# Finishing each group's output inside the expert stage instead of after it

## The chip, the cores and the metric

The kernel runs on one core of a Trainium2 chip. The metric is the device time of one execution in microseconds (us), taken as the median over runs. The engines are TensorE (PE in the views; PEld is its weight load), VectorE (DVE), ScalarE (ACT), GpSimd (POOL) and SyncE (SP), which here only issues transfers. Each engine runs its own list of instructions in order and waits on semaphores for the others.

## The reference

Four layers follow each other on a tensor of 8 sequences of 512 tokens with 128 features, in float32: a state-space scan, two layers of local attention with a gated feed-forward part, a mixing layer with a triangular product of two small networks, and a layer with attention over the 8 sequences and a mixture of experts. The parts that the change touches are the end of the last layer and the product that closes the program:

```
z = h + experts(layernorm(h))        # 8 experts, the best 2 of each token weighted by softmax
out = x1 + s_out * silu(z)           # what the change moves
```

Here `s_out` is the output of the mixing layer and `x1` the residual stream ahead of it; both are in SBUF, complete, before the expert stage has come far. In the program's names `z` is kept in the slot of the attention's keys (columns 128 to 255 of `qkv`).

## The kernel before

The 4096 tokens lie as tiles of 128 (the partitions) by 128 features. The last stage handles them by position block m (4 of them, MT) and by half h of the sequences (4 sequences each, HALF): group g = 2m + h, eight groups, each of four tiles, so 128x512 elements. Groups 0 and 1 are written out, groups 2 to 5 are a loop of two turns on every engine, groups 6 and 7 are written out.

In each group PE's `group` (L2277) runs ten expert steps e: at step e the two up-products of expert e (L2290, four matmuls in the trace), and the down-products of expert e - 2 (L2299, 16 matmuls). The up-products of experts 0, 1 and 2 thus come ahead of the down-products of expert 0. ACT's `group` (L1215) applies Gelu to each up-product (L1227); VectorE's `group` (L1776) adds each expert's tiles, weighted by the gates, to `e_acc` (L1786, four tiles an expert, one semaphore step after the fourth).

The same lists hold the work of the groups ahead, at fixed expert steps (STEP = 1; in group 0 FIRST_STEP = 5):

- PE: `turn_att` (L2200 to L2205, transposes of the next group's attention rows) at step 2, `project_att` (L2210) at step 3, `turn_e_z` (L2216) at step 5, `route` (L2222) at step 6.
- ACT: `copy_att` (L1171) at step 2, `copy_e_z` (L1175) at step 5, and at step 6 the two softmax exponentials, `attention_exp` (L1163) of block m + 1 and `router_exp` (L1167) of group g + 1. Exp and Gelu need different function tables, which ACT loads in between.
- VectorE: the attention sums of block m + 1 (L1625 to L1655; `attention_out` at step 7), the norm of the next group (L1665 to L1679) and, after the last expert, `router_gates` (L1690 to L1711) of the next group, whose result the first L1786 of that group needs.
- GpSimd's `group` (L905): `stage` of the next group (L836: the copy L840 that `turn_att` waits for, and the sum L844), the attention's products (L827), `e_rstd_of` (L848, L850), the weighted values (L834), and last `store` (L852, copy L855), which waits for the group's last addition and puts `e_acc` into the slot of `qkv`. So `stage` for the group after next comes right behind `store`.

Group 6 has no attention work ahead (`pos` is false), group 7 has nothing ahead (`ahead` is false). When all groups are through, all engines meet (`meet(..., 6)`, L322), and a tail runs over the four blocks m: ACT's Silu in place on 128x1024 (L1252), VectorE's product with `s_out` into `fin` (L1851) and sum with `x1` into `fo` (L1853), both double-buffered, and SP's store of 512 KB (L627). The third block waits until the first store has freed its buffer (L1848).

```
for m in range(MT):
    v = qkv[:, m, :, P:2 * P]
    act.activation(v, v, ACT.Silu).then_inc(z_silu_done.sem, 1)
```

Of the kernel before, what the change touches and what calls it, by code (L numbers as in the profile page):

```python
# [22 lines left out]
ALU = mybir.AluOpType  # L23
ACT = mybir.ActivationFunctionType
# [51 lines left out]
def build(nc, I, out):  # L76
    with ExitStack() as ctx:
# [229 lines left out]
        equal = wT[:, 0, 0:MT * EXP * EXP].rearrange("p (m a b) -> p m a b", m=MT, a=EXP)  # L307

        cut = Cut(second_end)
        fin = cut(2, NB, P)  # L310
        fo = cut(2, NB, P)

# [225 lines left out]
        def batch(a, b):  # L540

            return a[:, bass.ds(b * SEQ, SEQ)]

        QUARTERS = 4

        def quarter(a, i):
# [6 lines left out]
        def _(sp):  # L553
# [65 lines left out]
                sp.dma_start(xn1.rearrange("p (b m d) -> p b m d", b=NB, m=MT)[:, b], x_view[:, b]).then_inc(x_reloaded, 16)  # L619
            for dst, src in second_list:  # L620
                sp.dma_start(dst, src).then_inc(second_weights_loaded, 16)
            for nth in range(5, 7):
                meet(sp, "sp", nth)
            out_v = out.rearrange("b (m p) d -> p m b d", p=P)
            for m in range(MT):
                sp.wait_ge(z_final_done.sem, z_final_done.at(m, 1))
                sp.dma_start(out_v[:, m], fo[:, m % 2]).then_inc(z_stored[m % 2], 16)  # L627
            for s in z_stored:
                sp.wait_ge(s, 16 * MT // 2)


        @block.gpsimd
        def _(pool):
# [268 lines left out]
            l1_turn(NB - 2, True, True, False, 2)  # L902
            l1_turn(NB - 1, True, False, False, 1)

            def group(m, h, ahead, pos, first=False):  # L905
                g = m * 2 + h
                if first:
                    products_pv(0, 1, (HALF, HALF + 1))
                    rstd(NB, -2, mid_aggr_done, mid_var_done, mid_rstd_done)
                    products_pv(0, 1, (HALF + 2, HALF + 3))  # L910
                    rstd(NB, -1, mid_aggr_done, mid_var_done, mid_rstd_done)
                if ahead:
                    stage(g + 1, m if h == 0 else m + 1, 1 - h)
                if pos:
                    products_qk(m + 1, h)
                if ahead:
                    e_rstd_of(g + 1)
                if pos:
                    products_pv(m + 1, h, range(h * HALF, (h + 1) * HALF))
                store(g, m, h)  # L920

            group(0, 0, True, True, True)
            group(0, 1, True, True)
# [2 lines left out]
                group(m, 1, True, True)  # L926
            group(MT - 1, 0, True, False)
            group(MT - 1, 1, False, False)
            meet(pool, "pool", 6)


        @block.scalar
        def _(act):
# [235 lines left out]
            def copy_att(g):  # L1169
                act.wait_ge(e_att_turned.sem, e_att_turned.at(g, 1))  # L1170
                act.activation(e_attT, bank[0][:, :], ACT.Copy).then_inc(e_attT_copied.sem, 1)  # L1171

            def copy_e_z(g, h):
                act.wait_ge(e_z_turned.sem, e_z_turned.at(g, 1))
                act.activation(e_zT[:, h], bank[0][:, :], ACT.Copy).then_inc(e_zT_copied.sem, 1)  # L1175
# [39 lines left out]
            def group(m, h, ahead, pos, first=False):  # L1215
                g = m * 2 + h
                step = FIRST_STEP if first else STEP
                for e in range(EXP):
                    if first and e == TAIL_E:
                        tail_mlp()  # L1220
                    for f in range(2):
                        n = 2 * e + f
                        act.wait_ge(e_up_filled.sem, e_up_filled.at(g, up_index(n, first) + 1))
                        if f == 0:

                            act.wait_ge(e_y_filled.sem, e_y_filled.at(g, e - 1))
                        act.activation(e_hid[:, e % 2, f], bank[2 + n % 4][:, :], ACT.Gelu, bias=up_bias[:, 3 * KT + n:3 * KT + n + 1]).then_inc(e_gelu_done.sem, 1)  # L1227
                    if first and e == 5:
                        act.wait_ge(z2_turned.sem, z2_turned.at(NB, 0))
                        act.activation(z2T, bank[1][:, :], ACT.Copy).then_inc(z2T_copied.sem, 1)  # L1230
                    if ahead:
                        if e == step + 1:
                            copy_att(g + 1)
                        if e == min(step + 4, EXP - 1):
                            copy_e_z(g + 1, 1 - h)
                        if e == min(step + 5, EXP - 1):
                            if pos:
                                attention_exp(m + 1, h)
                            router_exp(g + 1)

            group(0, 0, True, True, True)
            group(0, 1, True, True)
# [2 lines left out]
                group(m, 1, True, True)  # L1245
            group(MT - 1, 0, True, False)
            group(MT - 1, 1, False, False)
            meet(act, "act", 6)

            for m in range(MT):  # L1250
                v = qkv[:, m, :, P:2 * P]
                act.activation(v, v, ACT.Silu).then_inc(z_silu_done.sem, 1)  # L1252


        @block.vector
        def _(dve):
# [519 lines left out]
            def group(m, h, ahead, pos, first=False):  # L1776
# [4 lines left out]
                for e in range(EXP):  # L1781
                    dve.wait_ge(e_y_filled.sem, e_y_filled.at(g, e + 1))
                    if e:
                        dve.wait_ge(e_y_added.sem, e_y_added.at(g, e))
                    for i in range(MT):
                        ins = dve.scalar_tensor_tensor(out=e_acc[:, h, i], in0=bank[6 + e % 2][:, i * P:(i + 1) * P], scalar=gates[:, h, i, e:e + 1], in1=e_acc[:, h, i],  # L1786
                                                       op0=ALU.mult, op1=ALU.add)
                    ins.then_inc(e_y_added.sem, 1)
                    if first:
                        if e == 0:  # L1790
                            make_x_mid(NB)
                        if e == 1:
                            norm_x_mid(NB)
                            score_sum(0, 1)
                            sum_pv(0, 1, (HALF, HALF + 1))
                        if e == 2:
                            sum_pv(0, 1, (HALF + 2, HALF + 3))
                            attention_out(0, 1)
                        if e == step:
                            project_att(g + 1, 1 - h)  # L1800
                            sum_qk(m + 1, h, own[0:2])
                            e_normed(g + 1, 1 - h)
                        if e == step + 1:
                            finish(NB)
                            sum_qk(m + 1, h, own[2:4])
                            score_max(m + 1, h)
                        if e == step + 2:
                            router_logits(g + 1)
                            score_sum(m + 1, h)
                            sum_pv(m + 1, h, own)  # L1810
                            attention_out(m + 1, h)
                            router_gates(g + 1, 1 - h)
                    else:
                        if pos and e == step - 1:
                            sum_qk(m + 1, h, own[0:1])
                        if ahead and e == step:
                            project_att(g + 1, 1 - h)
                        if pos and e == step:
                            sum_qk(m + 1, h, own[1:2])
                        if ahead and e == step + 1:  # L1820
                            e_normed(g + 1, 1 - h)
                        if pos and e == step + 1:
                            sum_qk(m + 1, h, own[2:4])
                            score_max(m + 1, h)
                        if ahead and e == step + 3:
                            router_logits(g + 1)
                        if pos and e == step + 4:
                            score_sum(m + 1, h)
                        if pos and e == step + 5:
                            sum_pv(m + 1, h, own)  # L1830
                        if pos and e == EXP - 1:
                            attention_out(m + 1, h)
                        if ahead and e == (EXP - 1 if pos else step + 5):
                            router_gates(g + 1, 1 - h)
# [5 lines left out]
                group(m, 1, True, True)  # L1840
            group(MT - 1, 0, True, False)
            group(MT - 1, 1, False, False)
            meet(dve, "dve", 6)

            for m in range(MT):
                dve.wait_ge(z_silu_done.sem, m + 1)
                if m >= 2:
                    dve.wait_ge(z_stored[m % 2], 16 * (m // 2))  # L1848
                so = s_out.rearrange("p (s m c) -> p m s c", s=NB, m=MT)[:, m]
                xo = x1.rearrange("p (s m c) -> p m s c", s=NB, m=MT)[:, m]  # L1850
                dve.tensor_tensor(fin[:, m % 2], so, qkv[:, m, :, P:2 * P], ALU.mult).then_inc(z_product_done.sem, 1)  # L1851
                dve.wait_ge(z_product_done.sem, z_product_done.at(m, 1))
                dve.tensor_tensor(fo[:, m % 2], fin[:, m % 2], xo, ALU.add).then_inc(z_final_done.sem, 1)  # L1853


        @block.tensor
        def _(pe):
# [464 lines left out]
                group(m, 1, True)  # L2322
            group(MT - 1, 0, True)
            group(MT - 1, 1, False)
            meet(pe, "pe", 6)


def rotary_tables():
# [34 lines left out]
```

## Time and profile before

| What | Value |
|---|---|
| Median of 3 runs | 1579.92 us (1578.38 to 1580.11) |
| The profiled execution | 1582.34 us |
| Its span, first to last instruction | 1580.6 us |
| Mean granted clock of TensorE, share of full speed | 0.964 |
| Busy share of the span: PE, DVE, POOL, ACT | 92%, 78%, 61%, 56% |
| Expert stage, about | 1290 to 1563 us |
| PE busy in 1375 to 1563 us | 178.98 of 188 us |

The span is what the views are measured in; the time of the execution has 1.7 us more around it. The busy shares are averages over stages with different limits. The views used are the chain that ended last, the timelines of the engines (instructions in order, merged where alike, with the idle time ahead of them and what ended it), the list of transfers, and stretches with the granted clock. Start times count from the first instruction.

### The profile page before, as it was taken

Reading aid. Unit: us, or ns where it says so; the run is one execution under the profiler, and the core shown is the slowest. Engines: PE = TensorE matmul, PEld = TensorE weight load, DVE = VectorE, ACT = ScalarE, POOL = GpSimd, SP = SyncE. Lnnn points to the kernel's source line nnn. Section 1 sums busy time; section 2 is a strip of 40 time slices with the busy share of each in tenths; the row PEclk is TensorE's granted clock in tenths of the full one; section 3 lists DMA queues with packets and bytes.
Section 4 is the critical chain, followed back from the end, with each engine's and each line's share of the span. In section 5 each row is a group of like instructions: output and inputs, shape, how many; then the busy total and the mean of one; then the engine's idle time right before and its main releaser. Section 6 shows DMA issues by size and latency. Waiting matters only on the chain. (4 is left out here: it accounts for less than half of the span.)

```text
span 1580.6 us, 31856 instructions
## 1 busy us (share of the span) xinstructions
PE 1458.2 (92%) x10076; PEld 904.4 (57%) x10076; DVE 1236.5 (78%) x2719; ACT 887.1 (56%) x2111; POOL 966.6 (61%) x1021
## 2 busy tenths in 40 slices
PE   4799999999979699999999979899999998899995
PEld 2366666666634256666666644455556566676764
DVE  5699999999946389999999966556666778888864
ACT  3678777787722277877778742323333444344443
POOL 5699999999811379999999931124323454443510
PEclk9899999999979799999999989989999999999998
DMA  5011110110110010111111041000000000000001
GB/s 146 14 25 25 30 29 21 30 23 18 24 55 0 20 32 22 31 23 23 23 30 30 21 120 49 0 1 1 0 0 0 0 1 1 1 1 0 0 1 53
DMA packets 35676, 36.52 MB, mean 23 GB/s; under 512 B 6207, under 2 KB 25750, under 8 KB 35606
## 3 DMA queue, kind: packets, MB, share of 16 engines
q1 hardware_dynamic: 35524, 35.62, 8.9%
q8 instruction: 37, 0.61, 0.2%
q14 instruction: 33, 0.27, 0.1%
q10 hardware_dynamic: 82, 0.02, 0.0%
HBM read 14.66 MB, written 2.10 MB: 11 GB/s over the span
## 5 line engine op out<-in xcount | busy, mean ns | idle before, releaser
L1060 ACT ACTIVATE scratch<-bank,big,scratch 128x128 f32<-128x128 f32 x512 | 229.8, 462 | 35.7 <-DVE big L1409 35.7
L680 POOL TENSOR_TENSOR scratch<-scratch,pow_half 128x8 f32<-128x8 f32 x128 | 212.1, 1657 | 11.6 <-POOL scratch L676 2.0
L982 ACT ACTIVATE scratch<-bank 128x512 f32<-128x512 f32 x192 | 114.9, 599 | 123.3 <-PE bank L1898 103.8
L765 POOL TENSOR_TENSOR big<-big 128x512 f32 (+1 forms) x128 | 163.9, 1281 | 8.5 <-DVE big L1427 8.2
L1227 ACT ACTIVATE scratch<-bank,scratch 128x512 f32<-128x512 f32 x128 | 82.0, 685 | 136.9 <-PE bank L2299 115.4
L1420 DVE TENSOR_TENSOR_SCAN big<-big,bank 128x512 f32<-128x512 f32 x128 | 155.5, 1215 | 2.3
L1893 PE MATMUL bank<-scratch 128*128 128x512 f32 x256 | 141.1, 635 | 15.3 <-DMA scratch<-in_L_ffn_w 8.6
L2299 PEld LDWEIGHTS bank<-scratch 128*128 128x128 f32 x1024 | 124.1, 194 | 29.8 <-issue 23.4
L1956 PE MATMUL bank<-big,scratch 128*128 (+1 forms) x256 | 132.7, 601 | 0.0
L2044 PE MATMUL bank<-big,scratch 128*128 (+1 forms) x256 | 131.2, 595 | 0.0
L2299 PE MATMUL bank<-scratch 128*128 128x128 f32 x1024 | 125.4, 278 | 5.1 <-DVE rot_raw L1786 3.2
L2290 PE MATMUL bank<-scratch 128*128 128x512 f32 x256 | 121.4, 607 | 3.5 <-ACT scratch L1227 2.2
L1413 DVE SCALAR_TENSOR_TENSOR bank<-bank,scratch,big 128x512 f32<-128x512 f32 x128 | 96.5, 754 | 29.1 <-PE bank L1956 29.1
L1786 DVE SCALAR_TENSOR_TENSOR rot_raw<-bank,scratch,rot_raw 128x128 f32<-128x128 f32 x256 | 71.4, 342 | 46.8 <-PE bank L2299 45.4
L1060 ACT ACTIVATION_READ_ACCUMULATOR scratch<-bank,big,scratch 128x1 f32 x512 | 106.5, 208 | 0.0
L1907 PEld LDWEIGHTS bank<-ident,scratch 128*128 128x128 f32 x512 | 62.8, 143 | 75.2 <-issue 33.3
L1291 DVE TENSOR_REDUCE scratch<-scratch 128x8 f32<-128x512 f32 x128 | 87.0, 680 | 17.3 <-ACT scratch L971 16.0
L1427 DVE SCALAR_TENSOR_TENSOR big<-bank,scratch,big 128x512 f32<-128x512 f32 x128 | 96.1, 751 | 2.4
L1407 DVE TENSOR_REDUCE bank<-bank 128x4 f32<-128x512 f32 x128 | 88.7, 693 | 10.2 <-PE bank L2038 5.4
L805 POOL TENSOR_SCALAR scratch<-scratch 128x4 f32<-128x4 f32 x32 | 6.2, 193 | 139.0 <-DVE scratch L1559 138.4
L971 ACT ACTIVATE scratch<-bank 128x512 f32<-128x512 f32 x128 | 76.8, 601 | 25.3 <-PE bank L1893 25.3
L1143 ACT ACTIVATE scratch<-bank,scratch 128x512 f32<-128x512 f32 x92 | 63.2, 687 | 48.5 <-PE bank L2162 48.5
(252 smaller groups left out, 3447.2 us busy)
## 6 DMA issues: line engine op xcount, KB each, us to landing
scratch<-scratch SPq DMA_DIRECT2D x112, 128.0 KB, 2.3
big<-in_L_attn_x SPq DMA_DIRECT2D x16, 256.0 KB, 4.5
scratch<-in_L_attn_W SPq DMA_DIRECT2D x4, 512.0 KB
scratch<-big SPq DMA_DIRECT2D x16, 128.0 KB, 2.2
out<-scratch SPq DMA_DIRECT2D x4, 512.0 KB, 3.2
scratch<-big SPq DMA_DIRECT2D x16, 127.8 KB, 2.3
scratch<-in_L_ffn_wqkv SPq DMA_DIRECT2D x2, 768.0 KB
scratch<-in_L_attn_h_w SPq DMA_DIRECT2D x4, 256.0 KB
```

Source lines behind the costliest of these rows:

```text
L680: pool.tensor_tensor(rnorm[:, m % 2, h8], sumsq_c[:, h8], pow_half[:, 0:HEADS], ALU.pow).then_inc(rnorm_done.sem, 1)
L765: pool.tensor_tensor(batch(y_all, b), batch(y_all, b), ch[:, s % 2], ALU.add).then_inc(y_added.sem, 1)
L982: ins = act.activation(out_ap, in_ap, ACT.Copy)
L1060: ins = act.activation(probs[:, eo, r], bank[4 + eo][:, r * KEYS:(r + 1) * KEYS], ACT.Exp, scale=rnorm[:, m % 2, HEADS + h:HEADS + h + 1], ...
L1413: dve.scalar_tensor_tensor(out=bank[6][:, :], in0=bank[6][:, :], scalar=abc[:, 1, s:s + 1], in1=batch(u_all, b), op0=ALU.add, op1=ALU.mult ...
L1420: dve.tensor_tensor_scan(hs, abar[:, s % 2], bank[6][:, :], 0.0, ALU.mult, ALU.add).then_inc(scan_done.sem, 1)
L1427: dve.scalar_tensor_tensor(out=ch[:, s % 2], in0=bank[7][:, :], scalar=abc[:, 2, s:s + 1], in1=hs, op0=ALU.add, op1=ALU.mult).then_inc(sca ...
L1893: pe.matmul(bank[w][:, :], hpad[:, WIN + t * P:WIN + (t + 1) * P], wqkv[:, w], start=True, stop=True).then_inc(proj_filled.sem, 1)
L1956: pe.matmul(bank[6][:, :], wbc[:, 0, s % NSH], xt0[:, at], start=True, stop=True).then_inc(scan_b_filled.sem, 1)
L2044: pe.matmul(bank[7][:, :], wbc[:, 1, s], batch(xt0, b), start=True, stop=True).then_inc(scan_c_filled.sem, 1)
L2290: pe.matmul(bank[2 + n % 4][:, :], m_up[:, e, f * P:(f + 1) * P], e_zT[:, h], start=True, stop=True).then_inc(e_up_filled.sem, 1)
L2299: ins = pe.matmul(bank[6 + x % 2][:, i * P:(i + 1) * P], e_hid[:, x % 2, f, i * P:(i + 1) * P], m_dn[:, x, f], start=(f == 0), stop=(f == 1))
```

## The change

Silu, product and sum are done per group. ACT applies Silu to the group before in the middle of a group (`z_silu(g - 1)` behind `router_exp` at step 6; for group 6 at step 1 of group 7). GpSimd multiplies and adds in place in the slot of `qkv` (`finish_group(g - 1)` behind `store(g)`), and SP stores each group's 256 KB. The last group does not go through `store`: VectorE's last additions signal tile by tile, ACT writes Silu of each 128x128 tile straight from `e_acc` into the slot, after a Silu of one element, and VectorE multiplies and adds tile by tile. The meeting ahead of the tail and the buffers `fin` and `fo` go.

```diff
@@ sync engine
-            for nth in range(5, 7):
-                meet(sp, "sp", nth)
+            meet(sp, "sp", 5)
...
-            for m in range(MT):
-                sp.wait_ge(z_final_done.sem, z_final_done.at(m, 1))
-                sp.dma_start(out_v[:, m], fo[:, m % 2]).then_inc(z_stored[m % 2], 16)
+            for g in range(2 * MT):
+                m, h = g // 2, g % 2
+                sp.wait_ge(z_final_done.sem, z_final_done.at(g, 1))
+                sp.dma_start(out_v[:, m, h * HALF:(h + 1) * HALF], qkv[:, m, h * HALF:(h + 1) * HALF, P:2 * P]).then_inc(z_stored[g % 2], 16)
@@ GpSimd
+            def finish_group(g, m, h):
+                wait_alone(pool, z_silu_done.sem, z_silu_done.at(g, 1))
+                z = z_slot(m, h)
+                pool.tensor_tensor(z, z, of_group(s_out, m, h), ALU.mult).then_inc(z_product_done.sem, 1)
+                wait_alone(pool, z_product_done.sem, z_product_done.at(g, 1))
+                pool.tensor_tensor(z, z, of_group(x1, m, h), ALU.add).then_inc(z_final_done.sem, 1)
...
-                store(g, m, h)
+                if ahead:
+                    store(g, m, h)
+                if not first:
+                    finish_group(g - 1, m if h else m - 1, 1 - h)
...
-            meet(pool, "pool", 6)
@@ ScalarE
+            def z_silu(g, m, h):
+                act.wait_ge(e_stored.sem, e_stored.at(g, 1))
+                z = z_slot(m, h)
+                act.activation(z, z, ACT.Silu).then_inc(z_silu_done.sem, 1)
...
                             router_exp(g + 1)
+                            if not first:
+                                z_silu(g - 1, m if h else m - 1, 1 - h)
+                    elif e == 1:
+                        z_silu(g - 1, m, 0)
+                if not ahead:
+                    act.activation(pexp[:, 0, 0:1], pow_half[:, 0:1], ACT.Silu)
+                    for i in range(MT):
+                        act.wait_ge(e_y_added.sem, e_y_added.at(g, EXP + i))
+                        act.activation(z_slot(m, h, i, 1), e_acc[:, h, i:i + 1], ACT.Silu).then_inc(z_silu_done.sem, 1)
...
-            meet(act, "act", 6)
-            for m in range(MT):
-                v = qkv[:, m, :, P:2 * P]
-                act.activation(v, v, ACT.Silu).then_inc(z_silu_done.sem, 1)
@@ VectorE
-                    ins.then_inc(e_y_added.sem, 1)
+                        if not ahead and e == EXP - 1:
+                            ins.then_inc(e_y_added.sem, 1)
+                    if ahead or e < EXP - 1:
+                        ins.then_inc(e_y_added.sem, 1)
...
-            meet(dve, "dve", 6)
-            for m in range(MT):
...
+            n, g = MT - 1, 2 * MT - 1
+            dve.wait_ge(z_final_done.sem, z_final_done.at(g - 1, 1))
+            for i in range(HALF):
+                z = z_slot(n, 1, i, 1)
+                dve.wait_ge(z_silu_done.sem, z_silu_done.at(g, i + 1))
+                dve.tensor_tensor(z, z, of_group(s_out, n, 1, i, 1), ALU.mult).then_inc(z_product_done.sem, 1)
+            for i in range(HALF):
+                z = z_slot(n, 1, i, 1)
+                dve.wait_ge(z_product_done.sem, z_product_done.at(g, i + 1))
+                ins = dve.tensor_tensor(z, z, of_group(x1, n, 1, i, 1), ALU.add)
+            ins.then_inc(z_final_done.sem, 1)
@@ TensorE
-            meet(pe, "pe", 6)
```

`z_slot(m, h, lo, n)` is the view of n tiles of a group in the slot of `qkv`, `of_group(a, m, h, lo, n)` the same tiles of `s_out` or `x1`.

## Rows read from the trace of the kernel before

**Rows 1.** The chain that ended last: start, length, engine and line, all in us.
```profile
1562.30 0.53 DVE rot_raw L1786 x2
...
1563.84 1.28 ACT L1252
...
1565.13 1.06 ACT big L1252
...
1568.73 3.22 DMA out<-scratch
...
1575.70 1.23 DVE scratch L1853
```

**Rows 2.** The page's DMA issues: out<-in, queue, count, KB, us to landing.
```profile
scratch<-scratch SPq DMA_DIRECT2D x112, 128.0 KB, 2.3
...
out<-scratch SPq DMA_DIRECT2D x4, 512.0 KB, 3.2
```

**Rows 3.** Timeline of PE, 1333 to 1533 us: start, us, line, tile, [idle before <- releaser].
```profile
1333.88 1.98 PE L2290 MATMUL bank<-scratch 128*128 128x512 f32 x4 [2.19 <-ACT scratch L1227]
...
1347.45 3.75 PE L2299 MATMUL bank<-scratch 128*128 128x128 f32 x16 [3.25 <-DVE rot_raw L1786]
...
1376.58 0.65 PE L2204 MATMUL bank<-ident,scratch 128*128 128x128 f32 x4 [0.76 <-POOL scratch L840]
...
1407.47 0.60 PE L2204 MATMUL bank<-ident,scratch 128*128 128x128 f32 x4
...
1420.67 0.66 PE L2216 MATMUL bank<-ident,scratch 128*128 128x128 f32 x4 [1.19 <-DVE scratch L1679]
...
1441.76 0.90 PE L2204 MATMUL bank<-ident,scratch 128*128 128x128 f32 x4 [1.88 <-POOL scratch L840]
1442.46 3.37 PE L2290 MATMUL bank<-scratch 128*128 128x512 f32 x4
...
1508.48 0.66 PE L2204 MATMUL bank<-ident,scratch 128*128 128x128 f32 x4 [1.72 <-POOL scratch L840]
...
1531.57 2.05 PE L2299 MATMUL bank<-scratch 128*128 128x128 f32 x16 [0.91 <-ACT scratch L1227]
```

**Rows 4.** Timeline of POOL: a sum with nothing beside it, then group boundaries.
```profile
1238.93 1.27 POOL L883 TENSOR_TENSOR scratch<-big,scratch 128x512 f32<-128x512 f32 x1
...
1404.63 0.61 POOL L840 COPY scratch<-big 128x512 f32 x1
1405.20 1.44 POOL L844 TENSOR_TENSOR scratch<-big,scratch 128x512 f32<-128x512 f32 x1
...
1440.17 0.82 POOL L855 COPY big<-rot_raw 128x512 f32 x1 [5.50 <-DVE rot_raw L1786]
```

**Rows 5.** Timeline of ACT, expert steps 6 and 7 of group 3.
```profile
1426.15 1.28 ACT L1163 ACT_TABLE_LOAD   x1
1427.44 0.63 ACT L1163 ACTIVATE oT<-oT 128x512 f32<-128x512 f32 x1
...
1428.21 1.28 ACT L1227 ACT_TABLE_LOAD   x1
1429.51 1.26 ACT L1227 ACTIVATE scratch<-bank,scratch 128x512 f32<-128x512 f32 x2
```

**Rows 6.** Timeline of ACT, the same steps of group 6.
```profile
1527.16 0.23 ACT L1167 ACTIVATE scratch<-scratch 128x32 f32<-128x32 f32 x1
1528.96 1.28 ACT L1227 ACT_TABLE_LOAD   x1 [1.57 <-PE bank L2299]
```

**Rows 7.** Stretches: start:end, PE busy, PEld, DVE, ACT, POOL, granted clock, DMA, GB/s.
```profile
1347.00:1351.00 4.00, 3.54 (x17) 3.58 (x17) 3.71 (x15) 0.00 (x0) 0.00 (x0) 0.50 0.00 0
1442.00:1446.00 4.00, 4.00 (x12) 2.12 (x11) 3.67 (x6) 0.60 (x1) 4.00 (x5) 0.57 0.00 0
```

**Rows 8.** Timeline of DVE: the router's gates of groups 0 and 3.
```profile
1292.13 0.42 DVE L1703 TENSOR_TENSOR scratch<-scratch 128x256 f32<-128x256 f32 x1
...
1405.43 1.49 DVE L1703 TENSOR_TENSOR scratch<-scratch 128x256 f32<-128x256 f32 x1
```

More of the change, by code:

```diff
@@ L309, in build @@
         cut = Cut(second_end)
-        fin = cut(2, NB, P)
-        fo = cut(2, NB, P)
         x_loaded, rows_loaded, wud_loaded, tables_loaded, rows_zeroed = (sem(n) for n in ("x_loaded", "rows_loaded", "wud_loaded", "tables_loaded", "rows_zeroed"))
@@ L542, in batch, with z_slot, of_group @@
             return a[:, bass.ds(b * SEQ, SEQ)]
+        def z_slot(m, h, lo=0, n=None):
+            n = HALF if n is None else n
+            return qkv[:, bass.ds(m, 1), bass.ds(h * HALF + lo, n), P:2 * P].rearrange("p a s c -> p (a s) c")
+        def of_group(a, m, h, lo=0, n=None):
+            n = HALF if n is None else n
+            return a.rearrange("p (s m c) -> p m s c", s=NB, m=MT)[:, bass.ds(m, 1), bass.ds(h * HALF + lo, n)].rearrange("p a s c -> p (a s) c")
         QUARTERS = 4
@@ L621, in _ @@
                 sp.dma_start(dst, src).then_inc(second_weights_loaded, 16)
-            for nth in range(5, 7):
-                meet(sp, "sp", nth)
+            meet(sp, "sp", 5)
             out_v = out.rearrange("b (m p) d -> p m b d", p=P)
-            for m in range(MT):
-                sp.wait_ge(z_final_done.sem, z_final_done.at(m, 1))
-                sp.dma_start(out_v[:, m], fo[:, m % 2]).then_inc(z_stored[m % 2], 16)
+            for g in range(2 * MT):
+                m, h = g // 2, g % 2
+                sp.wait_ge(z_final_done.sem, z_final_done.at(g, 1))
+                sp.dma_start(out_v[:, m, h * HALF:(h + 1) * HALF], qkv[:, m, h * HALF:(h + 1) * HALF, P:2 * P]).then_inc(z_stored[g % 2], 16)
             for s in z_stored:
-                sp.wait_ge(s, 16 * MT // 2)
+                sp.wait_ge(s, 16 * MT)
         @block.gpsimd
@@ L1842, in _ @@
             group(MT - 1, 1, False, False)
-            meet(dve, "dve", 6)
-            for m in range(MT):
[L1846 to L1853, printed above, removed]
+            n, g = MT - 1, 2 * MT - 1
[9 more added lines that the diff above has]
+            ins.then_inc(z_final_done.sem, 1)
         @block.tensor
```

## The prediction

> **What bounds the kernel now.** I read the end of the chain of waits first, because the change empties the end. The last expert tile is added at 1562.83 us (1562.30 + 0.53), and what follows is serial: a meeting of all engines, ACT's table load of 1.28, the first Silu of 1.06, then VectorE's products and sums and the stores, until the last sum ends at 1576.93 and the span at 1580.6 [rows 1]. That tail is 17.8 us long and TensorE has no work in it. The listing of DMA issues gives the landing time of a store [rows 2].
>
> Second, TensorE's timeline over the eight groups of the expert stage, since the work taken out of the tail is put there. TensorE (PE) runs almost without a gap, so whatever holds it is paid in full, and whatever happens beside it is free. The reader is to see three kinds of gap [rows 3]. At the start of an even group the transposes of the next attention rows (L2204) wait for GpSimd's copy L840: 0.76 us in group 2, 1.88 in group 4, 1.72 in group 6. At the start of odd groups there is no such wait (1407.47, no idle). In odd groups the transposes L2216 wait 1.19 for VectorE (group 5 has the same, one row stands for both). And at the last products of groups 1 and 6, PE waits 0.91 for ACT's Gelu (the row of group 6 stands for both).
>
> Third, the timelines of GpSimd and ACT around those gaps [rows 4 to 6], to see what stands in line ahead of L840 and ahead of the last Gelu.
>
> **The change, part by part.** The sum is made against the profiled execution, 1582.34 us with a span of 1580.6; it lies 2.4 above the median of 1579.92, so I add the sum to the median.
>
> *The tail.* Removed: the meeting, the four wide Silus and their table load, seven of eight half-stages of VectorE, and all but the last store. What is left after the last tile: ACT's Silu of 128x128, VectorE's product of it, four sums and one store of 256 KB. ACT takes 0.23 for 32 columns [rows 6] and 0.63 for 512 [rows 5], so 0.31 for 128 (estimate). VectorE takes 0.42 for 256 columns [rows 8] and 1.23 for 1024 [rows 1], so 0.29 for 128. Thus 1562.83 + 0.31 + 0.29 + 4 x 0.29 = 1564.6. From the last sum to the end of the span it is now 3.67; landing takes 3.2 for 512 KB and 2.3 for 128 KB [rows 2], so 256 KB should save 0.6: the span ends at 1567.7. **Term: -12.9** (bounds -12.3, if the smaller store saves nothing, to -13.6, if the small sums overlap). The table load for the last Silus is issued by a one-element Silu right after the last Gelu, over 3 us ahead of the last tile, so it is hidden; uncovered it would cost 1.28.
>
> *GpSimd's product and sum.* They stand behind the group's own copy L855 and ahead of the next group's L840. L855 starts when the last expert has been added (1440.17, 0.82 long), and L840 follows it at once; in group 4 PE waits for exactly that L840 [rows 3, 4]. So in the even groups 2, 4 and 6 the whole pair goes on the path. No row of before shows this product; the nearest is the sum L844 of the same shape at the same place: 1.44 us there, and 1.27 for such a sum with nothing beside it [rows 4]. I take 1.44 twice and 0.1 for the wait between them: 3.0 (bounds 2.5, two at 1.27, and 3.4, when VectorE's two-input step of 0.42 [rows 8] goes in between). A gain is excluded, since PE already waits there. In the odd groups 3 and 5, L840 ends at 1405.24 and PE comes at 1407.47 [rows 3, 4]: 2.2 of slack, and the step below makes PE still later, so nothing is paid. Group 0 finishes nothing, group 1's pair is the one paid at the start of group 2, and group 7 stages nothing. **Term: 3 x 3.0 = +9.0** (7.6 to 10.2). Their stores go through the sync engine's queue, which has nothing else to do by then.
>
> *ACT's Silu.* It goes behind the softmax exponentials of expert step 6 and ahead of the last two Gelus. In group 3 ACT goes from Exp's load straight into Gelu's load, and the Gelus start 0.02 after it [rows 5]; the last expert's products follow those Gelus without slack. One more table load (1.28) and half a wide Silu (0.6, as the Exp of that size, 0.63) make the last products 1.9 later. At the ends of groups 1, 3 and 5 this is free: there PE waits for L840 right after, and that wait shrinks by as much. At the ends of groups 2 and 4 an odd group follows, whose wait of 1.2 for VectorE takes up part: 0.7 is left. In group 6 ACT is free at 1527.39 and idle until 1528.96 [rows 6]: load and Silu end at 1529.3, so 0.3. In group 7 the Silu of group 6 sits at expert step 1, where ACT runs well ahead (uncovered, a load more of 1.28). **Term: 2 x 0.7 + 0.3 = +1.7** (0, if Silu and Exp share one load, so that only 0.6 comes in; to 4, if the odd groups absorb nothing).
>
> *TensorE's clock.* The granted clock fell to 0.50 after PE had idled 3.25 us in group 1 and to 0.57 of the stretch after 1.88 in group 4, and it did not fall after 1.72 or 2.19 [rows 3, 7]; that is the step from 2.4 to 1.2 GHz. A fall makes four products take 3.37 instead of 1.98 and the transposes 0.90 instead of 0.65: about 1.7. The waits at L840 become 0.76 + 3.0 - 0.8 = 3.0 in group 2 (ACT's delay at the end of group 1 is only 0.8, as ACT idles there too), 1.88 + 3.0 - 1.9 = 3.0 in group 4 and 1.72 + 3.0 - 1.9 = 2.8 in group 6. By the nearest row, 3.25, all three fall; group 4 pays already. **Term: 2 x 1.7 = +3.4** (0, none new, to 6.8, when the new waits of 1.9 at the ends of groups 2 and 4 fall as well).
>
> *VectorE beside GpSimd.* The router's gates run while GpSimd works. The comparison L1703 takes 0.42 with GpSimd idle, and 1.49 when GpSimd's L844 (1405.20 to 1406.64) is under way: it ends just after that one [rows 4, 8]. The new pair is put into this stretch. In groups 2 to 6 four gate steps then wait for the pair, the copy and L844 in place of L844 and the attention products, one each, so the gates end about where they did in odd groups and some 1.5 later in even ones, where PE itself is 3.0 later. I cost it at nothing.
> The Trainium skill, "SBUF — State Buffer", section "SBUF: two separate sides", says that a VectorE instruction with two SBUF inputs and a GpSimd instruction lock each other out for the whole instruction; the rows agree. By that rule, were both new instructions to push the gates as a whole, the sum would be that of the second rival instead of mine.
>
> **Sum:** -12.9 + 9.0 + 1.7 + 3.4 = +1.2. On the median that is **1581.1 us**: no change. A measurement of this kernel can tell about 0.2% (3.2 us) from none, so "same" is 1576.8 to 1583.1.
>
> **The rivals.**
> *Faster: the pair is cheap and the clock holds.* If the pair takes 2.5 and no further fall comes, the sum is -12.9 + 7.6 + 1.7 = -3.6, 1576.3; with a load shared by Exp and Silu 1574.6. For it: a wait of 2.19 left the clock up. Against it: 3.25 did not, and the waits come to 3.0.
>
> *Slower: the gates become late in the odd groups.* PE's third products of a group wait for the first addition (L1786), which needs the gates. Group 1 shows it: 3.25 of idle on L1786 [rows 3]. If the pair pushes the gates by its whole 3.0 in groups 3 and 5, and PE is only 1.9 later, PE idles 1.1 more and the clock falls (1.7): 2 x 2.8 = 5.6 on top of +1.2, so 1586.7. It decides from the point where the last gate step ends over 1.9 later than now, counted from the group's start. For it: the lock-out in [rows 8]. Against it: one VectorE step gives way to one GpSimd instruction, not two.
>
> *The tail does not shrink as said*, because the one-element Silu does not bring the table early: +1.3, inside the range.
>
> **How the numbers follow.** My forecast 0.50, of which 0.05 lies above 1583.1 (falls of the clock at the ends of groups 2 and 4 too: 1584 to 1586); the faster rival 0.30; the late gates 0.20. So faster 0.30, same 0.45, slower 0.25. The range runs from between the two figures of the faster rival to the slower one: 1575 to 1587. The likeliest case alone spans 1577 to 1584.
>
> **What would show it.** After the change the last store should be issued some 2 us behind the last addition, with under 5 us from there to the end. L2204 should wait near 3 us for L840 in groups 2, 4 and 6 with a granted clock of one half behind it, and not at all in 3 and 5. ACT should load three tables in expert steps 6 and 7 of groups 2 to 5, and PE wait 1.9 there. L2216 should no longer wait 1.2 in groups 3 and 5. A wait for L1786 in groups 3 and 5 would speak for the slower rival. I am wrong if L840 does not come 3 us later behind the last addition, or if PE takes the delay up elsewhere in the even groups.

## The result and the profile after

The changed kernel takes 1575.99 us (median of 20 runs, 1572.11 to 1579.8) against 1578.65 for the kernel before (20 runs, 1575.69 to 1582.02). The ratio is 0.998, 95% interval 0.9972 to 0.9988: faster by 1.9 to 4.4 us, where no change (+1.2) was forecast. The profiled execution took 1574.39 us with a span of 1572.7, mean granted clock 0.970.

The end first. In the timeline of all engines the last four tiles run through additions (L1813), Silu (L1271), product (L1878) and sum (L1882) one behind the other, and the one store (L635) goes out at 1569.91. Against the chain of before [rows 1] the meeting, the wide steps and three stores are gone, and the load of Silu's table at 1564.91 lies beside the last products.

```profile
1564.91 1.28 ACT L1268 ACT_TABLE_LOAD   x1
...
1567.14 1.13 DVE L1813 SCALAR_TENSOR_TENSOR rot_raw<-bank,scratch,rot_raw 128x128 f32<-128x128 f32 x4 [0.66 <-PE bank L2329]
1567.53 1.08 ACT L1271 ACTIVATE big<-rot_raw 128x128 f32<-128x128 f32 x4 [1.12 <-DVE rot_raw L1813]
1568.18 0.89 DVE L1878 TENSOR_TENSOR big<-big 128x128 f32<-128x128 f32 x4
1568.99 0.89 DVE L1882 TENSOR_TENSOR big<-big 128x128 f32<-128x128 f32 x4
1569.91 0.38 SPq L635 DMA_DIRECT2D out<-big  x1
```

TensorE's timeline is where [rows 3] are answered. Line numbers have moved: L2234 is `turn_att`, L2246 `turn_e_z`, L2252 `route`, L2320 and L2329 the up- and down-products, L848 the stage copy, L1250 Gelu. The reader is to see three things. The wait for Gelu ahead of the last products of a group is now 1.83, where PE had none in groups 2 to 5. The waits for the stage copy in groups 2, 4 and 6 are 1.01, 1.30 and 1.26: not the 3.0 of the forecast. And behind the wait at 1432.93 the sixteen products take 2.94 and the twelve up-products 6.13, against 2.05 and 5.32 behind the same wait at 1400.15.

```profile
1376.14 0.65 PE L2234 MATMUL bank<-ident,scratch 128*128 128x128 f32 x4 [1.01 <-POOL scratch L848]
...
1400.15 2.05 PE L2329 MATMUL bank<-scratch 128*128 128x128 f32 x16 [1.83 <-ACT scratch L1250]
1402.03 5.32 PE L2320 MATMUL bank<-scratch 128*128 128x512 f32 x12
...
1408.97 0.60 PE L2234 MATMUL bank<-ident,scratch 128*128 128x128 f32 x4
...
1420.81 0.60 PE L2246 MATMUL bank<-ident,scratch 128*128 128x128 f32 x4
...
1424.75 0.96 PE L2252 MATMUL bank<-scratch 128*128 128x8 f32 x8
...
1432.93 2.94 PE L2329 MATMUL bank<-scratch 128*128 128x128 f32 x16 [1.83 <-ACT scratch L1250]
1435.66 6.13 PE L2320 MATMUL bank<-scratch 128*128 128x512 f32 x12
...
1444.87 0.65 PE L2234 MATMUL bank<-ident,scratch 128*128 128x128 f32 x4 [1.30 <-POOL scratch L848]
1445.36 1.88 PE L2320 MATMUL bank<-scratch 128*128 128x512 f32 x4
...
1513.54 0.66 PE L2234 MATMUL bank<-ident,scratch 128*128 128x128 f32 x4 [1.26 <-POOL scratch L848]
...
1537.02 2.05 PE L2329 MATMUL bank<-scratch 128*128 128x128 f32 x16 [1.30 <-ACT scratch L1250]
```

The stretches say why (columns as in [rows 7]): the granted clock is 0.50, one of two levels, behind the Gelu wait at the end of group 3, and 1.00 behind the wait for the stage copy in group 4, where before it had fallen to 0.57 over the stretch [rows 7].

```profile
1434.00:1436.00 2.00, 2.00 (x10) 2.00 (x10) 2.00 (x3) 0.00 (x0) 0.76 (x1) 0.50 0.00 0
1445.00:1449.00 4.00, 4.00 (x26) 3.04 (x27) 2.46 (x8) 0.60 (x1) 4.00 (x5) 1.00 0.22 63
```

GpSimd's timeline into group 4 answers [rows 4]: product L916, sum L918 and the pause between them put 2.95 between the start of L916 and that of the stage copy L848.

```profile
1440.21 0.82 POOL L863 COPY big<-rot_raw 128x512 f32 x1 [5.45 <-DVE rot_raw L1813]
1440.99 1.26 POOL L916 TENSOR_TENSOR big<-big  x1
1442.52 1.47 POOL L918 TENSOR_TENSOR big<-big  x1 [0.27 <-POOL big L916]
1443.94 0.80 POOL L848 COPY scratch<-big 128x512 f32 x1
```

The copy L863 at the head of these rows (L855 before) waits for VectorE, not for PE. VectorE's timeline shows that it works on the attention sums L1674 until 1438.92 and adds the last expert of the group (L1813) only then, although PE's last products of the group had ended at 1435.87. So L863 starts 15.46 behind `route` (1440.21 - 1424.75), against 15.51 before (1440.17 - 1424.66): neither the Gelu wait nor the fall of the clock behind it moves GpSimd. It is the same in groups 1 and 5 (15.37 and 15.47, against 15.42 and 15.51).

```profile
1435.43 3.49 DVE L1674 TENSOR_REDUCE oT<-scratch 128x128 f32<-128x896 f32 x2
1438.84 1.12 DVE L1813 SCALAR_TENSOR_TENSOR rot_raw<-bank,scratch,rot_raw 128x128 f32<-128x128 f32 x4
```

ACT's timeline answers [rows 5]: a load and the Silu L1194 have come in ahead of Gelu's load, 1.94 from the start of the one load to that of the other.

```profile
1428.07 0.21 ACT L1184 ACTIVATE scratch<-scratch 128x32 f32<-128x32 f32 x1
1428.30 1.28 ACT L1194 ACT_TABLE_LOAD   x1
1429.59 0.63 ACT L1194 ACTIVATE big<-big  x1
1430.24 1.28 ACT L1250 ACT_TABLE_LOAD   x1
1431.53 1.27 ACT L1250 ACTIVATE scratch<-bank,scratch 128x512 f32<-128x512 f32 x2
```

The expert stage was then cut at two fixed instructions, `route` (L2222 or L2252) and `turn_att` (L2204 or L2234), in each kernel's PE timeline, and differences of start times were added up by kind of group. For example, into group 4 after the change: 1444.87 - 1424.75 = 20.12. The pieces from `turn_e_z` to `route`, 3.9 to 4.0 each, are left out.

| us, summed over groups | before | before, second trace (e7) | changed | changed, second trace (e0) |
|---|---|---|---|---|
| route to the next transposes, into 2, 4, 6 | 51.03 | 51.00 | 60.00 | 60.01 |
| the same, into 3, 5 | 30.11 | 30.12 | 34.00 | 34.00 |
| transposes to `turn_e_z`, groups 2, 4, 6 | 37.38 | 37.38 | 35.68 | 35.68 |
| the same, groups 3, 5 | 26.41 | 26.42 | 23.68 | 23.68 |
| route of group 6 to the last addition | 38.50 | 38.50 | 38.89 | 38.89 |
| last addition to the end of the span | 17.78 | 17.80 | 4.43 | 4.37 |

From the first column to the third that is +8.97, +3.89, -1.70, -2.73, +0.39 and -13.35, in sum -4.5. The spans themselves differ by 7.9 (1580.6 to 1572.7); the other 3.4 lie ahead of the first instruction that the change touches or in group 1's wait for L1786 and the clock behind it, which changed code does not reach and which varies between traces of one kernel: `route` of group 1 starts at 1359.58 and 1355.07 in the two traces of before, at 1356.32 and 1358.17 in the two of the changed kernel.

### The profile page after: what moved, and what is told of

It reads as the page before. It is cut to its first block and busy times, and to the rows that moved or that the text cites. A ratio compares the mean times of both kernels' runs of the same rounds, so it can differ in the third digit from the quotient of the medians.

```text
span 1572.7 us, 31900 instructions
## 1 busy us (share of the span) xinstructions
PE 1458.3 (93%) x10076; PEld 904.3 (57%) x10076; DVE 1227.3 (78%) x2719; ACT 899.4 (57%) x2127; POOL 984.6 (63%) x1034
## 5 line engine op out<-in xcount | busy, mean ns | idle before, releaser
L1250 ACT ACTIVATE scratch<-bank,scratch 128x512 f32<-128x512 f32 x128 | 82.1, 685 | 133.3 <-PE bank L2329 106.9
L2329 PEld LDWEIGHTS bank<-scratch 128*128 128x128 f32 x1024 | 126.3, 197 | 38.4 <-issue 32.4
L2329 PE MATMUL bank<-scratch 128*128 128x128 f32 x1024 | 128.4, 282 | 13.7 <-ACT scratch L1250 10.4
L2320 PE MATMUL bank<-scratch 128*128 128x512 f32 x256 | 120.9, 605 | 3.5 <-ACT scratch L1250 2.2
L1813 DVE SCALAR_TENSOR_TENSOR rot_raw<-bank,scratch,rot_raw 128x128 f32<-128x128 f32 x256 | 71.5, 342 | 54.8 <-PE bank L2329 53.8
```

The costliest lines, as they stand in the source:

```text
L2320: pe.matmul(bank[2 + n % 4][:, :], m_up[:, e, f * P:(f + 1) * P], e_zT[:, h], start=True, stop=True).then_inc(e_up_filled.sem, 1)
L2329: ins = pe.matmul(bank[6 + x % 2][:, i * P:(i + 1) * P], e_hid[:, x % 2, f, i * P:(i + 1) * P], m_dn[:, x, f], start=(f == 0), stop=(f == 1))
```

## The experiments

**e0, the changed kernel again.** No edit.

> The changed kernel itself, as the yardstick for the other three on the same chip, and a second trace of it. Theory A (the terms of the sum hold, and only the clock's term was wrong: the clock falls in the 1.8 us wait for the last Gelu at the end of a group, where at the ends of groups 1, 3 and 5 the wait for GpSimd's copy hides its cost): 2 to 4 us faster than before; PE's waits for the stage copy in groups 2, 4 and 6 are about 1.2 where the clock fell in the wait ahead of it, and about 3.0 where it did not; the sum of that wait and of PE's work since the wait for Gelu is the same either way. Rival B (the clock has no part in it, GpSimd's pair simply costs less than 9 us): from expert 5's products of groups 1, 3 and 5 to the transposes of the next group takes under 2.5 us more than before, whatever the clock does.

1575.59 against 1579.56: ratio 0.9969 (0.9957 to 0.9981). (The ratio is not the quotient of the two medians, which is 0.9975.) The trace of this run is the fourth column of the table above. From `route` to the transposes of groups 2, 4 and 6 it takes 9.0 more than before, so rival B, under 2.5 each, is out. The clock fell behind the Gelu waits of groups 1, 3 and 5, as in the first trace, so the other case, a wait of 3.0 in one piece, did not show itself here.

**e1, the pair in GpSimd's idle time.**

```diff
                 if ahead:
                     e_rstd_of(g + 1)
+                if late:
+                    finish_group(g - 2, m - 1, h)
...
                 if ahead:
                     store(g, m, h)
-                if not first:
-                    finish_group(g - 1, m if h else m - 1, 1 - h)
+                else:
+                    finish_group(g - 1, m, 0)
```

The pair is now that of the group two before; `late` is false in groups 0 and 1, which have none, and the pair of group 6 stays at the end of group 7.

> The product and sum on GpSimd move from behind the group's copy to behind the next norm's power, where GpSimd idles 9 to 10 us for ACT's exponential, and so no longer stand ahead of the stage copy. Theory A: the three waits for the stage copy fall below 0.5 and 9 us of delay go; but ACT's delay of 1.8 at the end of each group is no longer hidden behind that wait, nor are the falls of the clock in it (1.7 each, some 3 of 5): 4 to 8 us faster than the changed kernel, 7 to 11 faster than before. Rival B: the pair costs less than 9 where it is: 3 us or less faster than the changed kernel.

1573.24, ratio 0.9953 (0.994 to 0.9966): 2.4 less than the changed kernel's median, short of the 4 to 8 expected, and in the span that rival B gave; but B's ground, a cheap pair, is out by e0. The waits for the stage copy did go: `route` to the transposes of groups 2, 4 and 6 takes 52.76 in place of 60.00. Most of what is lost again is a new wait, for VectorE's norm steps: the pieces from the transposes to `turn_e_z` take 4.6 more in sum over groups 2 to 6. A fall of the clock at the end of group 2, now on the path, adds 1.6 into group 3. The timelines of GpSimd, VectorE and PE in group 3 show the new wait: the pair starts right behind the power L858, and so beside the four steps L1708, which take 2.82.

```profile
1418.11 1.02 POOL L858 TENSOR_TENSOR scratch<-scratch,pow_half 128x4 f32<-128x4 f32 x1
1419.11 1.27 POOL L916 TENSOR_TENSOR big<-big  x1
1420.64 1.27 POOL L918 TENSOR_TENSOR big<-big  x1 [0.26 <-POOL big L916]
```

```profile
1419.43 2.82 DVE L1708 TENSOR_SCALAR scratch<-rot_raw,scratch 128x128 f32<-128x128 f32 x4
```

```profile
1422.30 0.66 PE L2248 MATMUL bank<-ident,scratch 128*128 128x128 f32 x4 [0.92 <-DVE scratch L1708]
```

**e2, a copy in place of Silu.** The Silu function of groups 0 to 6 is left out.

```diff
-                act.activation(z, z, ACT.Silu).then_inc(z_silu_done.sem, 1)
+                act.activation(z, z, ACT.Copy).then_inc(z_silu_done.sem, 1)
```

> Groups 0 to 6 get a plain copy in place of Silu, so ACT loads no third table in expert steps 6 and 7 (the Silu function of those groups is left out). Theory A: the wait for the last Gelu shrinks from 1.8 to about 0.5, which by itself saves 1.4 us; but the wait for the stage copy is now one piece of 3.8 to 4.3 us in groups 2, 4 and 6, the clock falls in it, and nothing hides that (1.7 each): no change to 4 us slower than the changed kernel. Rival B (the clock has no part): 1 to 2 us faster than the changed kernel.

1578.44, ratio 0.9992 (0.9983 to 1.0001), against 0.9969 (0.9957 to 0.9981) for the changed kernel in the same comparison: with less work it is 2.85 us slower, by the medians. PE's timeline has the reason. The Gelu wait has shrunk to 0.41 in groups 2 to 5 and to 0.91 in groups 1 and 6, the waits for the stage copy are 3.62, 4.43 and 4.37, and behind each of them four up-products take over 3.0 in place of 1.88. The stretch behind the second gives the clock.

```profile
1375.30 0.65 PE L2234 MATMUL bank<-ident,scratch 128*128 128x128 f32 x4 [3.62 <-POOL scratch L848]
1375.79 3.03 PE L2320 MATMUL bank<-scratch 128*128 128x512 f32 x4
...
1431.43 2.05 PE L2329 MATMUL bank<-scratch 128*128 128x128 f32 x16 [0.41 <-ACT scratch L1250]
...
1444.85 1.11 PE L2234 MATMUL bank<-ident,scratch 128*128 128x128 f32 x4 [4.43 <-POOL scratch L848]
1445.75 3.04 PE L2320 MATMUL bank<-scratch 128*128 128x512 f32 x4
...
1514.23 1.11 PE L2234 MATMUL bank<-ident,scratch 128*128 128x128 f32 x4 [4.37 <-POOL scratch L848]
1515.14 3.62 PE L2320 MATMUL bank<-scratch 128*128 128x512 f32 x4
```

```profile
1445.00:1448.00 3.00, 3.00 (x7) 1.76 (x8) 2.44 (x8) 0.60 (x1) 3.00 (x4) 0.50 0.29 82
```

The piece from the transposes to `turn_e_z` in groups 2, 4 and 6 sums to 41.61, against 35.68 in the changed kernel: three falls for 5.9 us. Against that, the way into groups 3 and 5 became only 1.9 shorter (32.07 in place of 34.00). Rival B, by which e2 is 1 to 2 us faster, falls.

**e3, both edits.** The Silu function of groups 0 to 6 is left out.

> Both edits: the pair in GpSimd's gap and a copy in place of Silu for groups 0 to 6 (the function is left out there). What is left of the change is the shorter end. Theory A: 13 to 15 us faster than before, with waits of PE as in the kernel before (0.5 for the last Gelu, 0.3 to 1.4 for the stage copy) and hardly a fall of the clock in groups 2 to 6. Rival B, by which the end itself gives back less than 13: 8 to 11 us faster.

1570.97, ratio 0.994 (0.9927 to 0.9953): 8.6 us, the amount that the rival gave, not the 13 to 15 of theory A. The rival's ground does not hold, though: from the last addition to the end of the span it takes 4.45, so the end gave back 13.3 here too. The wait for the norm steps L1708, found in e1, is 1.2 to 2.4 in groups 1, 2, 3, 4 and 5 here, and takes back the rest: in groups 2 to 6 the pieces from the transposes to `turn_e_z` take 68.2, against 61.1 in e6, where that wait is 0.7 at most.

**e4, the pair behind the norm steps.** On top of e1:

```diff
                 if late:
+                    if ahead:
+                        wait_alone(pool, e_z_done.sem, e_z_done.at(g + 1, 1))
                     finish_group(g - 2, m - 1, h)
```

> As e1, but GpSimd starts the pair only when VectorE's four norm steps (the tensor_scalar that the transposes L2216 wait for) are done. In e1 these took 2.8 us beside the pair instead of 1.1, and PE waited 0.3 to 1.4 for them. Theory A with the lock (pair and norm steps shut each other out): the four steps are back at 1.1, PE's wait for them is gone or under 0.2, and the kernel is 2 to 4 us faster than e1, 9 to 12 faster than before. Rival (the norm steps are late for another reason): the waits of e1 stay and the time is that of e1.

1571.34 against 1579.22, ratio 0.9951 (0.9938 to 0.9965). The part about the lock holds: GpSimd starts the product when the steps are done, these take 1.11 again, and PE no longer waits for them in any group.

```profile
1419.79 1.28 POOL L916 TENSOR_TENSOR big<-big  x1 [1.80 <-DVE scratch L1710]
```

```profile
1418.28 1.11 DVE L1710 TENSOR_SCALAR scratch<-rot_raw,scratch 128x128 f32<-128x128 f32 x4
```

The expected time does not hold: 7.9 us instead of 9 to 12, and not to be told from e1. With the stage copy early, PE has no wait for it left that would hide a fall of the clock behind the Gelu wait. PE's timeline shows one, at the end of group 3; the transposes follow without a wait. In this trace `route` to the transposes is 18.6 to 18.7 into groups 3, 4 and 6 and 17.0 into 2 and 5: three falls of 1.65, all on the path.

```profile
1432.40 3.52 PE L2333 MATMUL bank<-scratch 128*128 128x128 f32 x16 [1.84 <-DVE rot_raw L1817]
...
1442.85 0.60 PE L2238 MATMUL bank<-ident,scratch 128*128 128x128 f32 x4
```

**e5, the same function without a third table load.** On top of e4, Silu as z times (0.5 + 0.5 tanh(z/2)):

```diff
-                act.activation(z, z, ACT.Silu).then_inc(z_silu_done.sem, 1)
+                act.activation(half_tanh(h), z, ACT.Tanh, scale=0.5).then_inc(z_silu_done.sem, 1)
...
+                t = half_tanh(h)
+                pool.tensor_scalar(t, t, 0.5, 0.5, ALU.mult, ALU.add).then_inc(z_gated.sem, 1)
+                wait_alone(pool, z_gated.sem, z_gated.at(g, 1))
+                pool.tensor_tensor(z, z, t, ALU.mult).then_inc(z_gated.sem, 1)
+                wait_alone(pool, z_gated.sem, z_gated.at(g, 2))
                 pool.tensor_tensor(z, z, of_group(s_out, m, h), ALU.mult).then_inc(z_product_done.sem, 1)
```

Not shown are the two buffers that `half_tanh` chooses from and the count `z_gated`; all stores count on one semaphore in place of two.

> e4 with Silu of groups 0 to 6 written as z times (0.5 plus 0.5 tanh(z/2)), which computes the same function: ACT makes the tanh, GpSimd four steps in place of two, in its idle time. If tanh is served by the table that Exp has loaded, ACT's delay at the end of a group shrinks from 1.8 to 0.4 and the kernel is 1 to 3 us faster than e4, near the copy kernel e6. If tanh needs a load of its own, it is as fast as e4. If the longer chain on GpSimd meets VectorE's steps, it is slower than e4.

1563.04, ratio 0.9897 (0.9882 to 0.9912): 16.2 us faster than before and 8.3 faster than e4, more than expected. The expectation names the shorter Gelu wait alone; the three falls behind it went too. In the traces, into groups 2 to 6 it takes 82.2 in place of 90.0, and from the transposes to `turn_e_z` 1.8 more; from `route` of group 1 on, the two traces differ by 6.3 in all, and ahead of it by another 1.5, which changed code does not explain. ACT's timeline in group 3 has no load ahead of the tanh L1208:

```profile
1422.06 1.28 ACT L1194 ACT_TABLE_LOAD   x1
1423.35 0.63 ACT L1194 ACTIVATE oT<-oT 128x512 f32<-128x512 f32 x1
1423.91 0.23 ACT L1198 ACTIVATE scratch<-scratch 128x32 f32<-128x32 f32 x1
1424.05 0.62 ACT L1208 ACTIVATE scratch<-big 128x512 f32 x1
1424.68 1.28 ACT L1264 ACT_TABLE_LOAD   x1
```

The Gelu wait is 0.41 to 0.46 in groups 2 to 5, the stage copy is waited for 1.33 in group 4, and the clock does not fall in groups 2 to 6:

```profile
1427.37 2.05 PE L2343 MATMUL bank<-scratch 128*128 128x128 f32 x16 [0.46 <-ACT scratch L1264]
...
1437.68 0.65 PE L2248 MATMUL bank<-ident,scratch 128*128 128x128 f32 x4 [1.33 <-POOL scratch L853]
```

**e6, e4 with a copy.** The Silu function of groups 0 to 6 is left out.

> e4 with a plain copy in place of Silu for groups 0 to 6 (the function is left out there): what stays is the shorter end and nothing on PE's path. Theory A: 13 to 15 us faster than before, the waits for the stage copy and for the last Gelu under 1.4 and 0.5, and the clock does not fall in groups 2 to 6. Rival (the end gives back less than 13 us): 9 to 11 us faster.

1564.1, ratio 0.9909 (0.9895 to 0.9924): 15.1 us, as theory A had it, and at the end 4.40 in place of 17.78, so the rival falls. Into groups 2, 4 and 6 it takes 51.08, as before (51.03) and 9.06 less than e2, which differs only in the pair's place: this is the price of the pair alone, 3.0 each. It is one trace of each kernel.

**e7, the kernel before again.** No edit.

> The kernel before, for a second trace. Theory A: the waits for the stage copy are again 0.8, 1.9 and 1.7 in groups 2, 4 and 6, and whether the clock falls after those of 4 and 6 differs from execution to execution (it fell in group 4 and not in 6 in the first trace). Rival: it falls at the same place again.

The waits came as expected, but the clock fell at the same place as in the first trace, in group 4 and not in group 6: the rival's case. PE's timeline:

```profile
1437.24 0.76 PE L2204 MATMUL bank<-ident,scratch 128*128 128x128 f32 x4 [1.87 <-POOL scratch L840]
1437.80 3.51 PE L2290 MATMUL bank<-scratch 128*128 128x512 f32 x4
...
1503.96 0.66 PE L2204 MATMUL bank<-ident,scratch 128*128 128x128 f32 x4 [1.71 <-POOL scratch L840]
```

So the fall in group 4 is in both traces of the kernel before; that it comes and goes there was not seen.

## Why the prediction was wrong

**The end** was forecast at -12.9 and gave -13.35, but not in the way that was added up. The forecast had one Silu, one product and four sums behind the last addition. VectorE does its four additions first, so all four products and four sums came behind them, and Silu, at 0.27 a tile, ran beside additions and products. The eight steps took 1.6 from 1568.27 to 1569.88, some 0.2 each where 0.29 had been estimated: more steps, each of them shorter. From the last sum to the end it was 2.8 instead of 3.1.

**The pair on GpSimd** was forecast at 3 x 3.0 in the even groups and nothing in the odd ones, and gave +8.97 by the table; e6 against e2 gives 9.06. Its bound of 1.27 for a sum was read from a row "with nothing beside it" [rows 4]; VectorE's steps L1567 stood beside that one, from 1237.86 to 1240.81.

**ACT's Silu** was forecast at +1.7 and gave +3.89 - 2.73 + 0.39 = +1.55. The wait for Gelu grew to 1.83; the odd groups took up 1.37 of the 1.95 each, since their wait of 1.2 for VectorE vanished.

**VectorE's gates** were costed at nothing, and no wait for L1813 came up in groups 3 and 5, so the slower rival did not occur. The gates did not end where they were expected, though: counted from `route`, 2.5 earlier than before in group 3 (17.65 for 20.13) and 0.4 later in group 4, where 1.5 had been expected. And the comparison that took 0.42 "with GpSimd idle" [rows 8] had GpSimd's small power L807 beside it (1291.72 to 1292.74), so not every GpSimd instruction holds such a step up. The lock-out cost time in another place: in e1, at the norm steps.

**The clock's term is the step that failed.** It said: "The waits at L840 become 0.76 + 3.0 - 0.8 = 3.0 in group 2 ..., 1.88 + 3.0 - 1.9 = 3.0 in group 4 and 1.72 + 3.0 - 1.9 = 2.8 in group 6. By the nearest row, 3.25, all three fall." That took the clock as unchanged up to those waits. The runs show that it had fallen already, behind the Gelu waits of 1.83 at the ends of groups 1, 3 and 5. PE's work between the two waits took about 1.8 longer, so the waits for the copy came out at 1.0 to 1.3, by that much shorter. Its cost lay inside a stretch whose end VectorE's sums and GpSimd set. The prediction had let the Gelu delay at the ends of these groups shrink the wait for the copy, but had not looked for a fall of the clock there. And group 4, which had a fall on the path before, has none there now: -1.70 in the table. The term was forecast at +3.4 and measured at -1.7. With it the sum goes from +1.2 to -4.5 in the traces; the runs give -1.9 to -4.4, and -3.0 to -6.8 in the second comparison, so the traces' sum lies just outside the first interval and inside the second. e2 is the test: with the Gelu wait ahead of it cut to 0.4 to 0.9, the wait for the copy is one piece of 3.6 to 4.4, and there the three falls come as the forecast had them, on the path, for 5.9 us.

The faster rival named the right sign and nearly the time (1576.3), with one of its two reasons: no new fall on the path. The other, a cheaper pair, did not hold. That its time came so near is luck: the 1.4 that it took off the pair stand in for the 1.7 of the fall in group 4 that went, which it did not have, and its sum was added to a median of 1579.92, where the longer series has 1578.65. The forecast also counted falls behind waits of 1.9 only as a tail of its range, and only where they would be on the path.

**Left open.** Where the clock falls behind a wait of 1.8 differs: at the ends of groups 1, 3 and 5 in both traces of the changed kernel, of 1 and 2 in e1, of 2, 3 and 5 in e4. Both traces of a kernel agreed, but the timed runs have no trace, so how often this holds is not known. The time from group 1's transposes to its `turn_e_z` was 16.7 or 18.0 to 18.3 from trace to trace, and was put down to the clock from the rows there, not tested. Nor does a run show a wait for the copy of 3.0 in one piece, as the prediction had it: those of e2 are 3.6 to 4.4.

## What to carry to other kernels

Two delays in a row are not a sum: ask which event ends the stretch, and whether a slower engine only arrives later at a wait that it would have had anyway. Work that leaves the end of a kernel should go where its engine is idle and the engine that it can lock out is not on the path. Here that place, together with a function from the table that is loaded anyway, turned 0.2% into 1.0%. A removal that makes a kernel slower, as in e2, is worth a look at the clock.

## What the hardware did that was not expected

Four one-input tensor_scalar steps of VectorE, SBUF to SBUF, took 2.82 beside GpSimd's product and 1.11 without it (e1, e4). The prediction had counted on the lock-out for two-input steps alone. The trace of the kernel before already had this: four such steps of another norm, L1567, took 2.95 beside GpSimd's product L862 and sum L883 (1237.86 to 1240.81; L883 is the first row of [rows 4]), and 1.11 at 1297.85 with GpSimd idle. The Trainium skill, "SBUF — State Buffer", section "SBUF: two separate sides", counts steps in a two-port performance mode to the lock as well; the trace agrees with a lock.

A tanh behind an exponential took no table load, while Silu behind the same exponential took one of 1.28 (e5 and the changed kernel). The Trainium skill, "ScalarE: Activation LUTs", section "Table sets: the hidden batching unit", lists exp and tanh in one set; the trace agrees.

The clock fell behind some waits of 1.83 and not behind others of the same length in one execution (groups 1, 3, 5 and groups 2, 4), and behind one of 1.87 but not of 2.19 in the kernel before (e7). Even 3.25 did not always bring it: behind that wait in group 1 the sixteen products took 2.02 in e3, with a granted clock of 1.00 from 1345 to 1349, and 3.42 in the changed kernel, behind 3.24, with 0.57 over the same stretch. The length of the one wait does not decide it.
